# Attention with a position table on one core: exponentials turned behind the other jobs in odd slots

## The chip, the cores and the metric

One core of a Trainium2 chip runs the whole kernel. The metric is the device time of one execution in microseconds, the median of several runs. PE is the matrix engine, DVE the vector engine, ScalarE (ACT in the rows) the activation engine, POOL GpSimd, and SP the engine whose queue issues most transfers.

## What is computed

The reference is a small tower over 4 sequences of 1024 tokens with rows of 256 numbers: a token stage (embedding, 4-head attention, a small layer), an attention with 16 heads and a table of positions that depend on the content, and a layer of experts. Only the second is touched by the change. Cut to what matters:

```python
G = jax.nn.sigmoid(sim)
P = jnp.flip(jnp.cumsum(jnp.flip(G, axis=-1), axis=-1), axis=-1)
P = jnp.minimum(P, T_MAX - 1)
E = jnp.einsum('bnc,ct->bnt', q, pos_emb)
w = P - P_floor
cope = w * E_ceil + (1.0 - w) * E_floor      # E at the two positions next to P
...
sim = jnp.einsum('bid,bjd->bij', q, k) * scale
sim = sim + cope
attn = jax.nn.softmax(sim, axis=-1)
out = jnp.einsum('bij,bjd->bid', attn, v)
return out.reshape(...) @ Wout + b_out
```

## The kernel before

The attention stage (`cope_stage`) works on 32 pairs of heads (`NPAIR`), two heads of 64 numbers side by side in the 128 partitions. A pair i has 8 tiles of 128 queries, and the stage is a walk over slots (i, t), t from 0 to 7. Every engine walks the same list of slots in its own program and order, and they meet at semaphores.

What happens to a tile, n = 8i + t + 1 being the one whose scores slot (i, t) makes:

- PE, `scores(n)`: for each of the two heads e a row of 128 x 1024 scores (L703), and on the first 160 keys the correction f from the position table (L706). The two heads' scores have one PSUM buffer each, so it waits for ScalarE's copies of tile n - 1 (`s_cp`). At the first tile of a pair it waits for f as well (`s_f`). That tile's scores are made in slot 7 of the pair before.
- ScalarE, `copy(n, e)` (L903): scores to `sx`, once the exponentials of tile n - 1 have read it.
- DVE, `maxima(n)` (L1103): the negated maximum of each row, for e = 0 and e = 1.
- ScalarE, `exps(n)` (L910): the exponentials into `ex` with their sums, at the end of the slot.
- PE, `turn_exps` (L717), in the next slot: the 16 blocks of 128 x 128 exponentials are turned, as four jobs "T" of four blocks, each into one PSUM bank. ScalarE empties each into `exT` (`turned_exps`, L895).
- PE, `products` (L731), in each even slot behind the scores: exT times the values, for two tiles at once, into `pv`. It waits until the last of the eight T jobs of those tiles has been emptied. DVE's `normalise` (L1114) multiplies by the reciprocals of the sums, which `recips` (L1109) makes in slots 3 and 7, PE's job "bc" spreads over the partitions, and ScalarE copies to `rcT`.

Beside this each slot has other jobs, most of them for pair i + 2: "q" and "k" (projections, L744), "kt" (the tail keys, L767), "V" (values, L758), "gate" (L781, L784), "P" (running sums of the gates, L798 and L801, in jobs 0 to 5 made in twos), "tab" (tables of the positions, L814, in twos), and for pairs before "bc" (L826) and "out" (the output projection, L841; once for two pairs, since one weight load serves both). Each job takes one PSUM bank of three (`NB = 3`), in turn, and PE's `take(j)` waits until ScalarE has emptied the bank of the job three before it. `turns(i, t)` lists a slot's jobs, and `order` strings these lists together: the list is both the order of PE and the order in which banks go round.

DVE's other work is the hinge sum f of pair i + 1: `first_hinge` (L1071, L1075, L1078) in slot (i - 1, 7), then 22 pairs of instructions (L1087, L1092) over up to 2560 numbers a partition, dealt out to the slots (`hinge_slot`), one part ahead of the maxima and one behind. The last releases `s_f`, in slot 6.

The order within a slot before the change. PE: scores, products (even slots), the four T jobs, the others. ScalarE: in even slots copy 0, copy 1, T, T, T, T; in odd slots copy 0, T, T, copy 1, T, T; then the others; then the exponentials; in slot 4 a check of the sums (`check`, L957, L959) behind them. DVE: hinge work, reciprocals (slots 3 and 7), normalising (slots 5 and 1), maxima, hinge work, adding of output rows (`add_rows`, L1119).

SP's queue loads weights for pairs ahead, each load behind a wait for the last job that read the buffer (`number("k", ...)`, `number("V", ...)`, `number("out", ...)`). POOL makes one addition a pair, behind the copy of the tail keys.

Of the kernel before, what the change touches and what calls it, by code (L numbers as in the profile page):

```python
# [13 lines left out]
P = 128  # L14
B, S, D = 4, 1024, 256
R = B * S
T = S // P
# [5 lines left out]
NPAIR = B * H2 // 2  # L23
# [517 lines left out]
def cope_stage(nc, keep, a, saved, turned):  # L541
# [3 lines left out]
    with ExitStack() as ctx:  # L545
# [51 lines left out]
        def turns(i, t):  # L597

            jobs = []
            if 0 <= i < NPAIR:  # L600
                jobs += [("T", i, 4 * t + x, "act") for x in range(4)]
            if t == 0:
                jobs += [("bc", i - 1, 1, "act")] + [("q", i + 2, h, "act") for h in range(2)]
            elif t == 1:
                jobs += [("kt", i + 2, 0, "act"), ("V", i + 2, 0, "act")] + [("gate", i + 2, x, "act") for x in range(6)]
            elif t == 2:
                jobs += [("P", i + 2, x, "act") for x in (0, 1)] + [("out", i - 1, x, "act") for x in (2, 3) if i % 2 == 0]
            elif t == 3:
                jobs += [("P", i + 2, x, "act") for x in (2, 3, 4, 5)]
            elif t == 4:  # L610
                jobs += [("bc", i, 0, "act"), ("V", i + 2, 1, "act")]
            elif t == 5:
                jobs += [("tab", i + 2, x, "act") for x in range(4)]
            elif t == 6:
                jobs += [("out", i, x, "act") for x in (0, 1) if i % 2]
            else:
                jobs += [("k", i + 2, h, "act") for h in range(2)]
            return [j for j in jobs if 0 <= j[1] < NPAIR]

        steps = range(-2, NPAIR + 1)  # L620
# [7 lines left out]
        def number(kind, pair, x, who="act"):  # L628
            return info[(kind, pair, x, who)][1]
# [246 lines left out]
        def _(act):  # L876
# [6 lines left out]
            def full(j):  # L883
                act.wait_ge(s_fa, info[j][1])
                return bank_of(j)

            def turned_exps(j):

                _, pair, x, _ = j
                t, e, h = x // 4, x // 2 % 2, x % 2  # L890
                w = full(j)
                quarter = QUARTERS * pair + t // 2
                if t % 2 == 0 and quarter:
                    act.wait_ge(s_pv, quarter)
                nc.scalar.activation(exT[:, e, 4 * h:4 * h + 4, t % 2 * P:(t % 2 + 1) * P],  # L895
                                     w[:, :].rearrange("p (k q) -> p k q", k=4), ACT.Copy).then_inc(s_ra, 1)

            def copy(n, e):

                act.wait_ge(s_S, 2 * n + e + 1)  # L900
                if n:
                    act.wait_ge(s_exp, 2 * (n - 1) + e + 1)
                nc.scalar.activation(sx[e][:, :], score[e][:, :], ACT.Copy).then_inc(s_cp, 1)  # L903
# [9 lines left out]
            def keys(j):  # L913

                _, pair, h, _ = j
                w, kp = full(j), k[pair % 2]
                bias = pmix[:, TAIL + KIND:TAIL + KIND + 1]
                if h == 0:
                    nc.scalar.activation(kp[:, TAIL:HB], w[:, TAIL:HB], ACT.Identity, bias=bias, scale=DH ** -0.5).then_inc(s_ra, 1)
                else:  # L920
                    nc.scalar.activation(kp[:, HB:S], w[:, :], ACT.Identity, bias=bias, scale=DH ** -0.5).then_inc(s_ra, 1)

            def tail_keys(j):

                _, pair, _, _ = j
                w = full(j)
                if pair:
                    act.wait_ge(s_kt, pair)
                for e in range(2):
                    at = slice(e * DH, (e + 1) * DH)  # L930
                    nc.scalar.activation(klate[at, e * DH:e * DH + LATE], w[at, EARLY:TAIL], ACT.Copy, scale=DH ** -0.5).then_inc(s_kl, 1)
                nc.scalar.activation(kg[:, :], w[:, 0:TAIL], ACT.Copy, scale=DH ** -0.5).then_inc(s_ra, 1)

            def values(j):

                _, pair, h, _ = j
                w = full(j)
                if h == 0 and pair >= 3:
                    act.wait_ge(s_pv, QUARTERS * (pair - 2))
                nc.scalar.activation(v[pair % 3][:, 4 * h:4 * h + 4, :], w[:, :].rearrange("p (t d) -> p t d", t=4), ACT.Copy).then_inc(s_ra, 1)  # L940
# [58 lines left out]
            def other(j):  # L999

                kind, pair, x, _ = j
                if kind == "q":
                    nc.scalar.activation(q[pair % 3][:, x * HB:(x + 1) * HB], full(j)[:, :], ACT.Copy).then_inc(s_ra, 1)
                elif kind == "k":
                    keys(j)
                elif kind == "V":
                    values(j)
                elif kind == "kt":
                    tail_keys(j)
                elif kind == "gate":  # L1010
                    gates(j)
                elif kind == "P":
                    sums(j)
                elif kind == "tab":
                    table(j)
                elif kind == "out":
                    back(j)
                else:
                    spread(j)

            for i, t in slots:
                jobs = [j for j in turns(i, t) if j[3] == "act"]
                turned, others = [j for j in jobs if j[0] == "T"], [j for j in jobs if j[0] != "T"]
                n = i * T + t + 1
                more = 0 <= n < NPAIR * T
                if more:
                    copy(n, 0)
                if more and t % 2 == 0:
                    copy(n, 1)
                for j in turned[:2]:  # L1030
                    turned_exps(j)
                if more and t % 2:
                    copy(n, 1)
                for j in turned[2:]:
                    turned_exps(j)
                for j in others:
                    other(j)
                if more:
                    exps(n)
                if t == 4 and 0 <= i + 2 < NPAIR:  # L1040
                    check(i + 2)
# [12 lines left out]
        def _(dve):  # L1054
# [43 lines left out]
            def maxima(n):  # L1098

                pair, t = divmod(n, T)  # L1100
                for e in range(2):
                    dve.wait_ge(s_cp, 2 * n + e + 1)
                    nc.vector.reduce_max(nmx[:, pair % 2, t, e:e + 1], sx[e][:, :], AX, negate=True).then_inc(s_max, 1)  # L1103

            def recips(pair, h):
                dve.wait_ge(s_exp, 2 * (T * pair + HALF_TILES * (h + 1)))
                if 2 * pair + h:
                    dve.wait_ge(s_ra, number("bc", pair if h else pair - 1, 0 if h else 1))
                nc.vector.reciprocal(rc[:, :, :], ssum[:, pair % 2, h * HALF_TILES:(h + 1) * HALF_TILES, :]).then_inc(s_rc, 1)  # L1109
# [12 lines left out]
            def hinge_slot(pair, m, part):  # L1122

                if not 0 <= pair < NPAIR:
                    return
                some = PORTIONS[m]
                if m == 0 and part == 0:
                    first_hinge(pair)
                    return
                here = 0 if m == 0 else (len(some) + 1) // 2  # L1130
                for n in some[:here] if part == 0 else some[here:]:
                    hinge(pair, n)

            for i, t in slots:
                pair, m = (i + 2, 0) if t == T - 1 else (i + 1, t + 1)
                hinge_slot(pair, m, 0)
                if t == 3 and 0 <= i < NPAIR:
                    recips(i, 0)
                if t == 7 and 0 <= i < NPAIR:
                    recips(i, 1)  # L1140
                if t == 5 and 0 <= i < NPAIR:
                    normalise(i, 0)
                if t == 1 and 0 <= i - 1 < NPAIR:
                    normalise(i - 1, 1)
                n = i * T + t + 1
                if 0 <= n < NPAIR * T:
                    maxima(n)
                hinge_slot(pair, m, 1)
                if t == 7 and 0 <= i < NPAIR and i % 2:
                    if i == 1:  # L1150
                        dve.wait_ge(s_saved, 16)
                    add_rows(i, 0)
                if t == 3 and 0 <= i - 1 < NPAIR and i % 2 == 0:
                    add_rows(i - 1, 1)
            dve.wait_ge(s_seen, 2 * NPAIR)
            for c in range(3):
# [626 lines left out]
```

## Time and profile before

| | us |
|---|---|
| median of 3 runs | 4645.0 |
| lowest, highest run | 4640.03, 4655.18 |
| profiled execution, its own time | 4650.56 |
| its span | 4648.6 |
| busy in the span: PE / DVE / ScalarE | 3912.6 / 3514.4 / 2424.8 |
| mean granted clock of PE | 0.888 of full |

The attention stage begins some 540 us into the span with little work, has DVE's hinge work from 587 us on, and ends near 3890 us. Its steady part, where all kinds of jobs run, is what the rows below are of: times are from the span's start. In the timelines of the rows an "x" behind an instruction counts records that were merged into one line, the time ahead of it is theirs together, and the bracket at the end is the idle time of the engine ahead of it with what ended that. A matmul of 32-bit numbers shows as two records. In the waits, the columns are the sum in microseconds, how many, and the longest. The granted clock is 1.00 at 2.4 GHz and 0.50 at 1.2 GHz.

### The profile page before, as it was taken

The numbers are of one execution on the slowest core, as the hardware profiler recorded it, in microseconds if no ns is written. First come the engines' busy times: TensorE is split into PE (matmuls) and PEld (weight loads), VectorE is DVE, ScalarE is ACT, GpSimd is POOL, SyncE is SP. The second block draws the span as 40 slices with busy tenths as digits, with TensorE's granted clock in tenths as the row PEclk, the third lists the DMA queues.
The fourth block names the chain that finished last, engine by engine and source line by source line (L and its number), as shares of the span: only waits on it lengthen the run. The fifth ranks groups of instructions, "written<-read, shape, count | busy, mean of one in ns | idle before, by whom it ended". The sixth has DMA issues, their size and how long they took to land. (4 is left out here: it accounts for less than half of the span.)

```text
span 4648.6 us, 54736 instructions
## 1 busy us (share of the span) xinstructions
PE 3912.6 (84%) x21448; PEld 2475.2 (53%) x21448; DVE 3514.4 (76%) x3216; ACT 2424.8 (52%) x4159; POOL 183.9 (4%) x212
## 2 busy tenths in 40 slices
PE   7998459998999998999999899999899874099991
PEld 3433335655565665655656565565656554056661
DVE  3667399999999999999999999999999964000002
ACT  3455236566666666666666666666666662011110
POOL 2000000000000000000000000000000000500005
PEclk9999679888999988999989899998989996599996
DMA  2000200000000000000000000000000000222213
GB/s 58 1 10 10 69 8 5 5 5 5 6 19 4 6 6 5 5 18 7 4 7 5 5 6 18 7 5 5 5 5 10 1 3 1 86 77 72 72 45 117
DMA packets 86670, 94.19 MB, mean 20 GB/s; under 512 B 19936, under 2 KB 75168, under 8 KB 86432
## 3 DMA queue, kind: packets, MB, share of 16 engines
q1 hardware_dynamic: 76576, 61.53, 4.3%
q0 software_dynamic: 9856, 29.37, 1.9%
q8 instruction: 164, 2.69, 0.2%
q14 instruction: 74, 0.61, 0.0%
HBM read 61.52 MB, written 29.36 MB: 20 GB/s over the span
## 5 line engine op out<-in xcount | busy, mean ns | idle before, releaser
L1092 DVE TENSOR_TENSOR f<-f,tmp 128x2560 f32<-128x2560 f32 (+10 forms) x704 | 1136.3, 1614 | 24.2
L1087 DVE SCALAR_TENSOR_TENSOR tmp<-p,tab 128x2560 f32<-128x2560 f32 (+10 forms) x704 | 1137.2, 1615 | 14.6
L895 ACT ACTIVATE exT<-bank 128x512 f32<-128x512 f32 x1024 | 544.6, 609 | 289.5 <-PE bank L717 289.5
L1103 DVE TENSOR_REDUCE nmx<-sx 128x1 f32<-128x1024 f32 x512 | 603.6, 1210 | 104.7 <-ACT sx L903 100.9
L717 PE MATMUL bank<-ident,ex 128*128 128x128 f32 x4096 | 539.9, 277 | 126.0 <-ACT exT L895 112.8
L703 PE MATMUL score<-k,q 64*128 64x512 f32 x2048 | 597.5, 702 | 54.9 <-DVE f L1092 54.3
L910 ACT ACTIVATE ex<-sx,nmx 128x1024 f32<-128x1024 f32 x512 | 582.1, 1144 | 36.2 <-DVE nmx L1103 36.2
L717 PEld LDWEIGHTS bank<-ident,ex 128*128 128x128 f32 x4096 | 448.0, 141 | 223.0 <-issue 188.3
L903 ACT ACTIVATE sx<-score 128x1024 f32<-128x1024 f32 x512 | 509.7, 1022 | 88.1 <-PE score L706 86.4
L731 PE MATMUL pv<-exT,values 128*64 128x256 f32 x4096 | 472.3, 383 | 7.7 <-DVE prod L1114 6.9
L703 PEld LDWEIGHTS score<-k,q 64*128 64x128 f32 x2048 | 215.4, 219 | 296.9 <-issue 281.7
L731 PEld LDWEIGHTS pv<-exT,values 128*64 128x64 f32 x4096 | 284.2, 137 | 160.4 <-issue 31.0
L1672 DVE COPY y<-py 128x512 f32<-128x512 f32 x32 | 22.1, 691 | 436.7 <-PE py L1643 436.7
L798 PE MATMUL bank<-upto,early 128*128 128x160 f32 x1024 | 274.3, 405 | 77.0 <-ACT exT L895 48.2
L970 ACT ACTIVATE p<-bank 128x480 f32<-128x480 f32 (+1 forms) x192 | 98.0, 568 | 346.6 <-PE bank L801 346.6
L706 PEld LDWEIGHTS score<-f,ident 128*128 128x128 f32 x1024 | 153.2, 195 | 217.9 <-issue 217.9
L798 PEld LDWEIGHTS bank<-upto,early 128*128 128x128 f32 x1024 | 197.3, 248 | 102.6 <-ACT exT L895 60.8
L744 PE MATMUL bank<-hT,wqk 128*128 128x512 f32 x512 | 237.2, 606 | 5.5 <-issue 2.9
L1657 ACT ACTIVATE hT<-ph 128x512 f32<-128x512 f32 x128 | 76.4, 597 | 298.4 <-PE ph L1634 298.4
L1634 PE MATMUL ph<-xT,w 128*128 128x512 f32 x512 | 223.5, 597 | 6.6 <-DVE xT L1667 6.6
L305 ACT ACTIVATE probs<-score,nmx 128x1024 f32<-128x1024 f32 x128 | 142.4, 1113 | 165.5 <-DVE nmx L208 165.4
L1643 PE MATMUL py<-w,hT 128*128 128x256 f32 x1024 | 223.2, 380 | 5.5 <-ACT hT L1657 5.5
(171 smaller groups left out, 4209.2 us busy)
## 6 DMA issues: line engine op xcount, KB each, us to landing
w<-in_L_ffn_w SPq DMA_DIRECT2D x16, 1024.0 KB, 10.9
x<-sorted_rows SPq DMA_DIRECT2D x8, 1024.0 KB, 6.2
sorted_results<-y POOLq DMA_DIRECT2D x8, 1024.0 KB, 10.9
turned_rows<-hT SPq DMA_DIRECT2D x4, 1024.0 KB, 4.3
saved_rows<-rows SPq DMA_DIRECT2D x1, 4096.0 KB, 13.9
hT<-turned_rows SPq DMA_DIRECT2D x4, 1024.0 KB, 5.5
wqk<-in_L_attn_Wq SPq DMA_DIRECT2D x32, 128.0 KB, 2.2
wqk<-in_L_attn_Wkv SPq DMA_DIRECT2D x32, 128.0 KB, 2.4
```

What stands on the lines that cost most here:

```text
L703: last = nc.tensor.matmul(score[e][:, h * HB:(h + 1) * HB], qp[at, t * P:(t + 1) * P], kp[at, h * HB:(h + 1) * HB], start=True, stop=(h == 1))
L717: last = nc.tensor.transpose(w[:, i * P:(i + 1) * P], ex[e][:, kt * P:(kt + 1) * P], ident[:, :])
L731: last = nc.tensor.matmul(pv[at, half], v[pair % 3][:, kt, at], exT[:, e, kt, :], start=(kt == 0), stop=(kt == T - 1))
L744: last = nc.tensor.matmul(w[:, :], wqk[:, 0 if kind == "q" else 1, c, :], hT[:, c, h * HB:(h + 1) * HB], start=(c == 0), stop=(c == KC - 1))
L798: nc.tensor.matmul(ws[e][:, i * TAIL:(i + 1) * TAIL], early[:, e, tile], upto[:, 0, :], start=True, stop=False)
L895: nc.scalar.activation(exT[:, e, 4 * h:4 * h + 4, t % 2 * P:(t % 2 + 1) * P], w[:, :].rearrange("p (k q) -> p k q", k=4), ACT.Copy).then_i ...
L903: nc.scalar.activation(sx[e][:, :], score[e][:, :], ACT.Copy).then_inc(s_cp, 1)
L910: nc.scalar.activation(ex[e][:, :], sx[e][:, :], ACT.Exp, bias=nmx[:, pair % 2, t, e:e + 1], accum_out=ssum[:, pair % 2, t, e:e + 1]).then ...
L1087: chain.link(nc.vector.scalar_tensor_tensor(line.rearrange("p (c r) -> p c r", r=PER), p2[:, a0:a1, :, :].rearrange("p a t r -> p (a t) r" ...
L1092: last = nc.vector.tensor_tensor(part, part, line, ALU.add)
L1103: nc.vector.reduce_max(nmx[:, pair % 2, t, e:e + 1], sx[e][:, :], AX, negate=True).then_inc(s_max, 1)
L1634: last = nc.tensor.matmul(ph[j % 3][:, :], w1[i][:, c, f * P:(f + 1) * P], xT[:, c, h * HB:(h + 1) * HB], start=(c == 0), stop=(c == KC - 1))
```

## The change

In odd slots the T jobs stand behind the slot's other jobs instead of ahead of them. The jobs "out" 2 and 3 go from slot 2 to slot 4, and "V" 1 goes from slot 4 to between the two pairs of tables of slot 5. ScalarE copies both heads' scores first in every slot and then follows the job list, as PE does. On DVE the reciprocals go behind the maxima of slots 3 and 7, and the second addition of rows goes from slot 3 to slot 5. No instruction is added, removed or changed in size.

```diff
@@ turns(i, t)
             jobs = []
-            if 0 <= i < NPAIR:
-                jobs += [("T", i, 4 * t + x, "act") for x in range(4)]
...
             elif t == 2:
-                jobs += [("P", i + 2, x, "act") for x in (0, 1)] + [("out", i - 1, x, "act") for x in (2, 3) if i % 2 == 0]
+                jobs += [("P", i + 2, x, "act") for x in (0, 1)]
...
             elif t == 4:
-                jobs += [("bc", i, 0, "act"), ("V", i + 2, 1, "act")]
+                jobs += [("bc", i, 0, "act")] + [("out", i - 1, x, "act") for x in (2, 3) if i % 2 == 0]
             elif t == 5:
-                jobs += [("tab", i + 2, x, "act") for x in range(4)]
+                jobs += [("tab", i + 2, x, "act") for x in (0, 1)] + [("V", i + 2, 1, "act")] + [("tab", i + 2, x, "act") for x in (2, 3)]
...
+            turned = [("T", i, 4 * t + x, "act") for x in range(4)]
+            jobs = jobs + turned if t % 2 else turned + jobs
             return [j for j in jobs if 0 <= j[1] < NPAIR]
@@ ScalarE
             for i, t in slots:
-                jobs = [j for j in turns(i, t) if j[3] == "act"]
-                turned, others = [j for j in jobs if j[0] == "T"], [j for j in jobs if j[0] != "T"]
                 n = i * T + t + 1
                 more = 0 <= n < NPAIR * T
-                if more:
-                    copy(n, 0)
-                if more and t % 2 == 0:
-                    copy(n, 1)
-                for j in turned[:2]:
-                    turned_exps(j)
-                if more and t % 2:
-                    copy(n, 1)
-                for j in turned[2:]:
-                    turned_exps(j)
-                for j in others:
-                    other(j)
+                for e in range(2 if more else 0):
+                    copy(n, e)
+                for j in turns(i, t):
+                    turned_exps(j) if j[0] == "T" else other(j)
                 if more:
                     exps(n)
@@ DVE
                 hinge_slot(pair, m, 0)
-                if t == 3 and 0 <= i < NPAIR:
-                    recips(i, 0)
-                if t == 7 and 0 <= i < NPAIR:
-                    recips(i, 1)
...
                 if 0 <= n < NPAIR * T:
                     maxima(n)
+                if t == 3 and 0 <= i < NPAIR:
+                    recips(i, 0)
+                if t == 7 and 0 <= i < NPAIR:
+                    recips(i, 1)
                 hinge_slot(pair, m, 1)
...
-                if t == 3 and 0 <= i - 1 < NPAIR and i % 2 == 0:
+                if t == 5 and 0 <= i - 1 < NPAIR and i % 2 == 0:
                     add_rows(i - 1, 1)
```

## Rows read from the trace of the kernel before

**Rows 1.** Windows, a double pair: length, PE, PEld, DVE, ACT, POOL, clock, DMA, GB/s

```profile
1904.00:2105.40 201.40, 184.21 (x1122) 120.32 (x1120) 191.97 (x137) 130.39 (x227) 1.19 (x2) 0.91 0.04 11
```

**Rows 2.** Waits of DVE, 664 to 3700 us: sum, how many, longest

```profile
DVE nmx L1103 <- ACT sx L903: 75.9, 121, 1.5
DVE rc L1109 <- ACT ex L910: 20.7, 15, 1.6
```

**Rows 3.** Waits of DVE in the double pair

```profile
DVE nmx L1103 <- ACT sx L903: 4.8, 8, 1.1
DVE rc L1109 <- ACT ex L910: 1.4, 1, 1.4
```

**Rows 4.** Groups by line, ScalarE, 664 to 3700 us

```profile
L910 ACT ACTIVATE ex<-sx,nmx 128x1024 f32<-128x1024 f32 x482 | 547.7, 1143 | 2.0 <-DVE nmx L1103 2.0
```

**Rows 5.** Timeline of DVE, the maxima of slot 7 of an odd pair

```profile
2078.03 1.22 DVE L1103 TENSOR_REDUCE nmx<-sx 128x1 f32<-128x1024 f32 x1 [0.65 <-ACT sx L903]
2079.92 1.22 DVE L1103 TENSOR_REDUCE nmx<-sx 128x1 f32<-128x1024 f32 x1 [0.67 <-ACT sx L903]
```

**Rows 6.** Waits of PE in the double pair

```profile
PE bank L717 <- ACT exT L895: 7.0, 8, 2.1
PE bank L798 <- ACT exT L895: 3.2, 4, 1.3
PE bank L814 <- ACT exT L895: 2.5, 2, 1.3
PE bank L798 <- ACT p L970: 1.6, 2, 0.8
PE bank L758 <- ACT exT L895: 1.4, 2, 0.7
PE bank L814 <- ACT tab L980: 1.3, 2, 0.6
```

**Rows 7.** Timeline of PE, values of slot 4, slot 5, start of slot 6

```profile
2046.87 2.05 PE L758 MATMUL bank<-wv,hT 128*128 128x128 f32 x16
2048.85 1.99 PE L703 MATMUL score<-k,q 64*128 64x512 f32 x8
...
2054.95 0.63 PE L717 MATMUL bank<-ident,ex 128*128 128x128 f32 x4 [2.06 <-ACT exT L895]
2056.84 2.02 PE L814 MATMUL bank<-pmix,q 64*128 64x96 f32 x16 [1.26 <-ACT exT L895]
2059.50 2.03 PE L814 MATMUL bank<-pmix,q 64*128 64x96 f32 x16 [0.64 <-ACT tab L980]
2061.28 3.00 PE L703 MATMUL score<-k,q 64*128 64x512 f32 x8
```

**Rows 8.** Timeline of ScalarE in the same slot 5

```profile
2053.32 1.00 ACT L903 ACTIVATE sx<-score 128x1024 f32<-128x1024 f32 x1
...
2058.87 0.87 ACT L980 ACTIVATE tab<-bank 128x384 f32<-128x384 f32 x2 [1.69 <-PE bank L814]
```

**Rows 9.** Windows, two stretches at a low clock in one pair (columns as rows 1)

```profile
2029.00:2039.00 10.00, 9.19 (x37) 5.96 (x36) 9.86 (x7) 4.11 (x8) 0.00 (x0) 0.52 0.01 2
2056.60:2063.40 6.80, 5.92 (x38) 4.78 (x40) 6.63 (x7) 3.33 (x8) 0.00 (x0) 0.50 0.00 0
```

**Rows 10.** Timeline of DVE, then of PE, where an even pair's f is ready

```profile
1973.50 0.24 DVE L1092 TENSOR_TENSOR f<-f,tmp 128x80 f32<-128x80 f32 x1
1973.84 2.82 DVE L1071 SCALAR_TENSOR_TENSOR f<-p,tab 128x2560 f32<-128x2560 f32 x1
...
1978.06 1.17 DVE L1103 TENSOR_REDUCE nmx<-sx 128x1 f32<-128x1024 f32 x1
...
1973.99 1.99 PE L703 MATMUL score<-k,q 64*128 64x512 f32 x8 [0.19 <-DVE f L1092]
```

**Rows 11.** Timeline where the last pair's f is ready

```profile
3784.12 3.48 PE L703 MATMUL score<-k,q 64*128 64x512 f32 x8 [9.78 <-DVE f L1092]
...
3789.17 1.22 DVE L1103 TENSOR_REDUCE nmx<-sx 128x1 f32<-128x1024 f32 x1 [5.19 <-ACT sx L903]
```

## The prediction

> **What bounds the kernel now.** I read the windows first. One double pair (an even and an odd one) takes 201.4 us. In it DVE is busy 191.97 us, PE 184.21 and ScalarE 130.39 [rows 1]. So DVE is nearly full, and PE looks nearly full too, but at a granted clock of 0.91. Next come DVE's waits. From 664 to 3700 us, about 30 of the 32 pairs, DVE waited 75.9 us for ScalarE's score copies (121 times) and 20.7 us for exponentials ahead of its reciprocals (15 times) [rows 2]; in one double pair 4.8 and 1.4 us, together 6.2 [rows 3]. It waits for nothing else there. Two loops therefore run side by side. DVE's own loop, without waits, would be 201.4 - 6.2 = 195.2 us for a double pair. The loop through PE and ScalarE (scores, copies, turns, exponentials) takes the whole 201.4 us and is what bounds the stage. ScalarE waited for DVE's maxima 2.0 us in all of the 3036 [rows 4], so DVE hardly ever holds it back.
>
> Why is PE's loop so long? PE's waits in the same double pair sum to 17.1 us, all for ScalarE to empty one of the three banks [rows 6]. Slot 5 shows the pattern. PE turns three banks of exponentials right behind its scores. ScalarE reaches them late (its copy starts at 2053.32 [rows 8]), so PE's fourth turn waits 2.06 us, the table jobs wait 1.26 us more, and then 0.64 us for a table copy [rows 7]. The granted clock falls to 0.52 and 0.50 in two stretches of each pair, behind such waits [rows 9].
>
> **The change, part by part.** The instructions stay the same in number and size; only their order on PE, ScalarE and DVE moves, and no transfer is added.
>
> (1) Odd slots, PE: other jobs first, turns last. The other jobs need no exponentials of this slot, so they run while ScalarE does its exponentials and copies. What goes of PE's waits in a double pair [rows 6]: the eight waits of the fourth turn, 7.0; of the 3.2 ahead of the sums the two in slot 3, 2.5 (1.3 each, the longest); the 2.5 ahead of the tables; the 1.4 ahead of the values; and the 1.3 between tables, which is worked out anew below. Together 14.7. Some 2.3 stay: the 0.7 left of the 3.2, and the 1.6 that the sums wait for the sums before them.
>
> (2) Slot 5 anew, with 0 at the start of PE's scores, which is 2048.85 in the slot shown. Scores take 2.7, to 2.7; tables 0 and 1 take 2.0, to 4.7; the values, 2.0 [rows 7], to 6.7. ScalarE starts its copies at 4.5 (2053.32); two of 1.00, a little overlapped, take 1.9, so to 6.4; both tables, 0.87 [rows 8], to 7.2. (From there it is ahead of PE, as a bank's copy takes it 0.5 to 0.6 us.) Tables 2 and 3 find their banks at about 7.3, a wait of 0.6, and end at 9.3. The four turns follow, some 0.5 us each (the fourth shows as 0.63), with about 0.2 of waiting: 11.6. The slot took 12.4 (2048.85 to 2061.28) and did not have the 2.0 us of values in it, which come from slot 4.
>
> (3) Slots 1, 3 and 7 in the same way. In slot 1 the gates wait for the tail keys, which ScalarE now copies behind both score copies: 0.1. In slot 3 the turns follow the last sums with 0.3 between them. In slot 7 nothing. New waits in a double pair: 2 x (0.8 + 0.1 + 0.3) = 2.4. PE's loop falls by 14.7 - 2.4 = 12.3, to 189.1 us, with the clock as it is. That is under DVE's 195.2, with 6 us in hand. If the two low stretches of a pair disappeared, PE would be earlier still, but that is worth nothing beyond DVE's loop.
>
> (4) The turns now end the odd slot, and the next even slot's products need the last of them copied. Between lie the scores, 2.7 us, and the copy takes 0.6: nothing. The cover is those scores; without it it would be 0.7 us four times a pair.
>
> (5) The second score copy moves ahead of two turned copies in odd slots. DVE's second maximum then stops waiting, 0.67 us in the case shown [rows 5]; it is one of the eight such waits in the 4.8 of rows 3, so nothing is added to the sum. The two turned copies behind it come 0.9 later, which is in the slot times above.
>
> (6) The reciprocal goes behind the maxima. The 1.4 us that it waited for exponentials [rows 3] was mostly a wait for ScalarE to get to the copy; DVE waited 0.65 us more for that right behind it [rows 5]. Its consumer, the spreading of reciprocals, is the next slot's: nothing. What is queued behind it on DVE is the hinge work, 0.13 us later, and that time was spent before too.
>
> (7) Output jobs and the row addition go two slots later in even pairs. Slot 2 loses 3.65 us of PE work and slot 4 gains it; the rows are added in slot 5. SP's next load of output weights waits for that job and comes two slots later; it is used in the next odd pair's slot 6, over 100 us on. The values' load moves by one slot and is used in the next pair's slot 1. POOL's one addition a pair waits for the tail keys' copy, which stands no later in ScalarE's order than before. Nothing for all of these.
>
> **What is late next.** With DVE as the bound, PE runs into the one thing that it takes from DVE at once: slot 7's scores need the finished hinge sum f. It already waited for it 0.19 us in the even pair [rows 10]. Behind f DVE has 4.2 us of own work, from 1973.74 to 1977.93 (the reciprocal of 0.13 moves away). Scores at full clock have their first half ready some 2.4 us after their start, and a copy takes 1.0, so with the 0.25 us from f to PE it is 3.7 after f: no wait. But a PE that has idled starts slowly. The last pair with hinge work shows it: PE waited 9.78 us for f, its scores then took 3.48 instead of 1.99, and DVE's maximum began 5.05 us behind their start [rows 11], 5.3 behind f. Against 4.2 that leaves DVE waiting 1.1 us. How long will PE idle there? What it has in hand must be waited somewhere: 6 us in a double pair with the clock as it is, about 12 if the two low stretches of each pair go. Even pairs have no output job in slot 6, 3.65 us less, so 4 to 7 us fall to them and 1 to 5 to odd ones. I take a low clock in all even and most odd pairs, 15 x 1.1 x 1.8 = 30 us. The ends are 0, if the clock holds, and the case of half clock throughout: the first half is then ready 4.8 after the start instead of 2.4, a wait of 1.9, and 15 x 2 x 1.9 = 57. I take 30, by the nearest row.
>
> The Trainium skill's page "TensorE: Matmul & The Clock Gate", in "HAM oscillation", warns that an engine idling between bursts is throttled again and starts each burst cold. By its rule every pair would lose that 1.1 us, 33 us in all.
>
> **The sum.** 96.6 us of DVE's waits [rows 2], less 1.2 that the start of the stage keeps, less 30: 65 us. Start-up and the last pair, where PE has few other jobs, I take as unchanged; by working its odd slots through, the two orders end within 0.2 us. The profiled execution took 4650.6 us around a span of 4648.6, and the median is 4645.0; 4645 - 65 = 4580 us.
>
> **Rivals.**
> A, the forecast: DVE bounds the stage, and what is left is the wait in slot 7. 4550 (no rest) to 4607 (57 left). Chance 0.68.
>
> B, PE's clock eats the gain. ScalarE's part of slot 5 is later in odd pairs, as its exponentials then wait for DVE, so PE still idles there, and the sums in slot 3 are work behind which the clock fell. With low stretches in slots 3, 5 and 7 together, DVE waits 1 to 2.5 us a pair: 30 to 75 of the 95 us stay. 4600 to 4625. For it: both stretches are there now [rows 9]. Against it: the waits ahead of them shrink from 2.1 to 0.3 in slot 3 and from 4.0 to 0.8 in slot 5. Chance 0.17. The same page's "second HAM failure mode" says that short idles from cycling through PSUM banks make the clock swing; by it this is the outcome.
>
> C, no change: the waits on banks only change their places, since three banks still couple PE and ScalarE, so PE's loop stays near 201. 4631 to 4659. Against it: slot 5 worked through. Chance 0.09.
>
> D, slower: other jobs in odd slots fill the three banks ahead of ScalarE's copies, PE stops there for longer than it did, and the clock falls in all four odd slots. A stretch is 6.8 to 10 us at half clock, so it costs 3.4 to 5. Two more of them a pair are 7 to 10 us against 6.2 gained on PE's loop; it decides from 1.5 more a pair on. At 8.7 the loop gains 2.5 a pair over now: 4645 + 30 x 2.5 = 4720. Chance 0.06.
>
> **How the numbers follow.** A measurement here tells 0.3%, 14 us, from no change. A and B are faster: 0.85; C 0.09; D 0.06. The likeliest time is 4580; the range goes from 4548, just under the 4550 at which all waits go, to 4622, near the end of B, which leaves out C and D and little more.
>
> **What would show it.** DVE's waits for ScalarE in the stage fall from 96.6 to about 30 us, all in slot 7; none at the reciprocals; a double pair takes 197 us. PE's waits for ScalarE's banks fall to 5 us a double pair, and new ones for f appear, 4 to 7 us in even and 1 to 5 in odd pairs. ScalarE's waits for DVE's maxima rise from almost nothing. It is wrong if DVE still waits in slots 4 to 6, if PE's waits on banks stay over 12 us, or if the clock has more than two low stretches in a pair.

## The result and the profile after

The changed kernel takes 4581.48 us (median of 4 runs, 4573.94 to 4583.26) against 4644.81 of the kernel before: a ratio of 0.9858, 95% interval 0.9838 to 0.9877, so 63 us less. Forecast were 4580 and faster. The profiled execution is the fastest of the four, 4573.94 us around a span of 4572.3.

To see where the time went I measure the stage itself, from the last instruction of DVE's first `first_hinge` to that of its 32nd. These are the timeline rows of DVE that begin and end it, of the kernel before:

```profile
591.01 0.50 DVE L1078 TENSOR_REDUCE seen<-tmp 128x1 f32<-128x336 f32 x1
...
3686.40 0.50 DVE L1078 TENSOR_REDUCE seen<-tmp 128x1 f32<-128x336 f32 x1
```

and of the changed one (its lines stand ten higher):

```profile
580.84 0.50 DVE L1068 TENSOR_REDUCE seen<-tmp 128x1 f32<-128x336 f32 x1
...
3617.44 0.50 DVE L1068 TENSOR_REDUCE seen<-tmp 128x1 f32<-128x336 f32 x1
```

The stage shrank from 3095.4 to 3036.6 us, by 58.8. The other 17.5 us by which the two spans differ lie ahead of it (10.2) and behind it (7.3). Nothing was changed ahead of it. Behind the mark the last two pairs still run in the new order, but they take as long as before (177.4 us before, 178.6 changed); the rest is the layer of experts, where nothing was changed. In the profiles of this study the stage begins anywhere between 580.8 and 599.2 us, so single times carry noise from outside the stage; below I give both. A second profile of the changed kernel has 3037.6.

DVE's waits in the changed kernel, 660 to 3640 us (sum, how many, longest), which answer to [rows 2]:

```profile
DVE nmx L1093 <- ACT sx L903: 44.4, 28, 1.9
```

The 20.7 us at the reciprocals are gone, and of 121 waits at the maxima 28 are left, 44.4 us. All of them are in slot 7. PE's waits in one double pair (1742.5 to 1939), against [rows 6]:

```profile
PE score L703 <- DVE f L1082: 12.6, 2, 8.6
PE bank L814 <- ACT tab L980: 5.8, 2, 3.7
PE bank L798 <- ACT p L970: 1.6, 2, 0.8
PE bank L781 <- ACT kgate L932: 0.8, 2, 0.4
PE bank L798 <- ACT exT L895: 0.7, 2, 0.3
```

The waits of the turns for their banks, 7.0 us, do not appear any more. Waits for banks came to 17.0 and are 8.9, and a new wait for f, 12.6 us, has taken the place of what was saved: PE now waits for DVE. ScalarE does so as well; its waits, 660 to 3640 us, against the 2.0 of [rows 4]:

```profile
ACT ex L910 <- DVE nmx L1093: 105.6, 45, 4.9
```

A window of the changed kernel, with the columns of [rows 1]: PE is busy for less, at a granted clock of 0.95 where it was 0.91.

```profile
1742.55:1940.39 197.84, 176.19 (x1123) 115.13 (x1121) 191.30 (x137) 130.63 (x226) 2.53 (x2) 0.95 0.02 6
```

What is left in slot 7 shows in the timelines of PE and then of DVE. The first score line is behind an even pair, the other one behind an odd pair:

```profile
1739.17 3.79 PE L703 MATMUL score<-k,q 64*128 64x512 f32 x8 [8.65 <-DVE f L1082]
1742.89 1.43 PE L706 MATMUL score<-f,ident 128*128 128x160 f32 x4
...
1837.21 3.52 PE L703 MATMUL score<-k,q 64*128 64x512 f32 x8 [3.97 <-DVE f L1082]
```

```profile
1738.68 0.24 DVE L1082 TENSOR_TENSOR f<-f,tmp 128x80 f32<-128x80 f32 x1
...
1744.95 2.35 DVE L1093 TENSOR_REDUCE nmx<-sx 128x1 f32<-128x1024 f32 x2 [1.90 <-ACT sx L903]
...
1842.49 2.35 DVE L1093 TENSOR_REDUCE nmx<-sx 128x1 f32<-128x1024 f32 x2 [1.41 <-ACT sx L903]
```

f is finished at 1738.92, PE starts the scores 0.25 us later and takes 3.79 us instead of 1.99, and DVE, done with its own work behind f, waits 1.90 us for the copy.

### The profile page after: what moved, and what is told of

Its sections match the earlier page's. It is cut to its first block and busy times, and to the rows that moved or that the text cites. A ratio compares the mean times of both kernels' runs of the same rounds, so it can differ in the third digit from the quotient of the medians.

```text
span 4572.3 us, 54796 instructions
## 1 busy us (share of the span) xinstructions
PE 3785.6 (83%) x21448; PEld 2392.3 (52%) x21448; DVE 3504.5 (77%) x3216; ACT 2432.0 (53%) x4159; POOL 196.9 (4%) x212
## 5 line engine op out<-in xcount | busy, mean ns | idle before, releaser
L703 PE MATMUL score<-k,q 64*128 64x512 f32 x2048 | 561.3, 670 | 226.4 <-DVE f L1082 226.4
L903 ACT ACTIVATE sx<-score 128x1024 f32<-128x1024 f32 x512 | 495.8, 1027 | 199.8 <-PE score L706 199.3
L717 PE MATMUL bank<-ident,ex 128*128 128x128 f32 x4096 | 573.2, 291 | 23.8 <-ACT exT L895 11.9
L717 PEld LDWEIGHTS bank<-ident,ex 128*128 128x128 f32 x4096 | 482.3, 150 | 149.5 <-issue 112.8
L703 PEld LDWEIGHTS score<-k,q 64*128 64x128 f32 x2048 | 194.8, 202 | 426.2 <-issue 426.2
L798 PE MATMUL bank<-upto,early 128*128 128x160 f32 x1024 | 208.7, 328 | 39.3 <-ACT p L970 27.4
L706 PE MATMUL score<-f,ident 128*128 128x160 f32 x1024 | 219.3, 337 | 0.0
L1633 PEld LDWEIGHTS py<-w,hT 128*128 128x128 f32 x1024 | 193.9, 190 | 38.2 <-ACT hT L1647 12.1
```

The costliest lines, as they stand in the source:

```text
L703: last = nc.tensor.matmul(score[e][:, h * HB:(h + 1) * HB], qp[at, t * P:(t + 1) * P], kp[at, h * HB:(h + 1) * HB], start=True, stop=(h == 1))
L706: nc.tensor.matmul(score[e][:, 0:TAIL], ident[:, :], fp[:, :, e * T + t, :], start=False, stop=True).then_inc(s_S, 1)
L717: last = nc.tensor.transpose(w[:, i * P:(i + 1) * P], ex[e][:, kt * P:(kt + 1) * P], ident[:, :])
L1633: last = nc.tensor.matmul(py[j % 3][:, k * D:(k + 1) * D], hT[:, f, t * P:(t + 1) * P], w2[i][:, f, :], start=(f == 0), stop=(f == FC - 1))
```

## Experiments

The theory: the loop through PE and ScalarE bounds before, the turns' place (the turns are the T jobs) shortens it, DVE bounds after, and the rest is the path from f through slow scores. The rivals: DVE's waits were on the path and the reorderings on ScalarE and DVE gained the time; or the banks still couple PE and ScalarE; or the rest has another cause than the clock. "Stage" is the length defined above, read from one profile of each kernel. The ratios are to the kernel before as it ran beside each of them, with medians of 4644.8 to 4649.7 us; so a difference between two of the medians is good to a few microseconds only.

| kernel | median us | ratio to before (95%) | stage us | DVE's waits, about 660 to 3640 |
|---|---|---|---|---|
| before | 4644.8 | 1 | 3095.4 | 96.6 (664 to 3700) |
| changed | 4581.5 | 0.9858 (0.9838 to 0.9877) | 3036.6 | 44.4 |
| changed_again | 4581.1 | 0.9852 (0.9840 to 0.9865) | 3037.6 | 45.5 |
| recips_only | 4648.3 | 0.9999 (0.9989 to 1.0010) | 3094.8 | 94.5 |
| copies_only | 4665.6 | 1.0041 (1.0025 to 1.0057) | 3120.4 | 123.8 |
| turns_only | 4576.5 | 0.9841 (0.9828 to 0.9853) | 3026.0 | 29.1 |
| dealt_as_before | 4592.4 | 0.9882 (0.9866 to 0.9897) | 3041.5 | 48.8 |
| recips_ahead | 4589.4 | 0.9871 (0.9856 to 0.9886) | 3037.1 | 42.1 |
| f_waited_late | 4538.7 | 0.9759 (0.9743 to 0.9774) | 2993.0 | none |
| ballast | 4558.0 | 0.9803 (0.9789 to 0.9818) | 3008.8 | 15.6 |
| ballast_more | 4547.1 | 0.9784 (0.9770 to 0.9797) | 2999.7 | 6.5 |
| before_f_late | 4634.0 | 0.9965 (0.9952 to 0.9977) | 3079.0 | 80.2 |
| before_few_hinges | 4609.7 | 0.9915 (0.9895 to 0.9936) | 3085.3 | not compared |
| after_few_hinges | 4258.7 | 0.9160 (0.9139 to 0.9181) | 2729.5 | not compared |

**The two loops.** In both kernels most of DVE's hinge work is left out from the third pair on, which leaves the loop through PE and ScalarE to itself:

```diff
             def hinge(pair, n):
 
+                if pair >= 2 and n < len(HINGES) - 1:
+                    return
                 l, a0, a1 = HINGES[n]
```

> The kernel before with all but the first and the last hinge pair of instructions left out on DVE from the third pair on (some 66 us of DVE work a pair less; the correction f is wrong). It shows the loop of PE and ScalarE alone. Theory (that loop bounds before): the double pair stays at 199 to 202 us and the time at 4620 to 4645. Rival (DVE bounds before already): several hundred us less.

> The changed kernel with the same DVE work left out (the correction f is wrong). Theory: PE's loop is 180 to 189 us a double pair, so the time falls by 15 x (8 to 17) us to 4330 to 4460. Rival (banks still couple PE and ScalarE, and the loop only moved with DVE): it stays within 20 us of 4581.

The windows of one double pair, first of the kernel before with few hinges:

```profile
1769.53:1970.93 201.40, 184.20 (x1122) 120.27 (x1120) 52.93 (x53) 130.27 (x227) 1.05 (x2) 0.91 0.02 6
```

then of the changed one with few hinges:

```profile
1731.84:1906.93 175.09, 168.77 (x1122) 110.13 (x1121) 51.75 (x52) 129.60 (x227) 1.04 (x2) 1.00 0.02 7
```

DVE is busy 53 us instead of 192, and the double pair before still takes 201.40 us, to the hundredth what it takes in [rows 1]. The loop of PE and ScalarE bounds it. In the changed kernel that loop alone takes 175 to 178 us in the double pairs of the stage, under the 180 to 189 that I expected; in the window shown the clock is 1.00, and I had worked with it as it was. The whole changed kernel with few hinges takes 4259 us and so falls by 323 us, more than the 4330 to 4460 expected, for the same reason. The rival of coupled banks fell.

As a whole the kernel before with few hinges takes 4610 us, under the 4620 to 4645 expected. Its stage is only 10 us shorter; the rest lies behind the stage's last mark (927 us to the end of the span instead of 962). There, in the last pair but one, PE has few other jobs, and DVE's hinge work did bound the kernel before: from the mark to the last pair's first scores it took 97.7 us, with 9.78 us of waiting for f at the end [rows 11], and without that work 66.5.

**The parts alone.** The kernel before with one part each:

```diff
# recips_only, DVE
-                if t == 3 and 0 <= i < NPAIR:
-                    recips(i, 0)
...
                     maxima(n)
+                if t == 3 and 0 <= i < NPAIR:
+                    recips(i, 0)
...
# copies_only, ScalarE
-                if more and t % 2 == 0:
+                if more:
                     copy(n, 1)
...
-                if more and t % 2:
-                    copy(n, 1)
```

> The kernel before with the reciprocals behind the maxima and nothing else. Theory (the loop through PE and ScalarE bounds the stage before the change): no change, 4645 within 5 us; DVE's 20.7 us of waits at the reciprocals turn into waits at the maxima. Rival (DVE's waits are themselves on the path, so a wait removed is time gained): up to 15 us less.

> The kernel before with ScalarE copying both heads' scores first in odd slots too, PE's order as it was. Theory: DVE's second maximum stops waiting, but the first turned copies come 0.9 us later and PE's fourth turn with them, four times a pair; that lies on the loop that bounds, so it is slower, 4645 + 32 x 4 x (0.5 to 0.9) = 4710 to 4760. Rival (DVE's waits count): 4610 to 4630.

The reciprocals alone do nothing: their 20.7 us moved to the maxima, which now wait 94.5. A wait taken from DVE at one place comes back at the next, and the rival falls here. Copying both scores first is slower by 0.41%, 19 us, where I expected 65 to 115. The wait that I named doubled. These are PE's waits, 660 to 3640 us, of that kernel:

```profile
PE bank L717 <- ACT exT L895: 209.6, 118, 3.0
PE bank L798 <- ACT p L970: 23.5, 29, 0.8
PE bank L798 <- ACT exT L895: 20.1, 58, 0.4
PE bank L814 <- ACT tab L980: 18.3, 29, 0.7
PE bank L814 <- ACT exT L895: 7.7, 23, 0.3
```

In the kernel before, the fourth turn waited some 105 us over the stage, but the sums, the tables and the values then 3.2, 2.5 and 1.4 us a double pair [rows 6], 15 times 7.1 or 107 us. Here sums and tables wait 27.8 and the values not at all: what PE waits for more at the turn, it waits for less at the next jobs. The balance is 26 us, close to the 25.0 by which the stage grew. I had counted the first and not the second. The rival forecast a gain; but DVE's waits did not fall here, they rose from 96.6 to 123.8 us, so its condition was not met, and `recips_only` speaks against it more directly.

`turns_only` is the other side: the kernel before with the T jobs behind the others in odd slots and ScalarE following PE, output and values jobs and reciprocals where they were.

```diff
-            if 0 <= i < NPAIR:
-                jobs += [("T", i, 4 * t + x, "act") for x in range(4)]
...
+            turned = [("T", i, 4 * t + x, "act") for x in range(4)]
+            jobs = jobs + turned if t % 2 else turned + jobs
...
+                for j in turns(i, t):
+                    turned_exps(j) if j[0] == "T" else other(j)
```

> The kernel before with the turns behind the other jobs in odd slots and ScalarE following PE's order, and neither the new dealing nor the reciprocals' move. Theory: this is the whole of the change that counts, 4585 to 4597. Rival (dealing and reciprocals each add to it): 4600 to 4610.

> The changed kernel as it is, on the same chip as turns_only and before_f_late, to set them against it. Expected: 4578 to 4584. If it lies at 4587 to 4592, the 8 us by which the kernel with the reciprocals ahead stood over it were the chip's.

It has the whole gain and more: 4576.5, under what either theory or rival gave, and a stage of 3026.0 us, 11 shorter than the changed kernel's. The times' intervals (0.9828 to 0.9853 and 0.9840 to 0.9865) overlap, and the stage is from one profile; the stages and DVE's waits (29.1 and 45.5) point the same way. So the gain is that of the turns' place, with ScalarE's order that goes with it, and the other parts of the change add nothing to it.

**The other parts taken back.** From the changed kernel, once the dealing of jobs ("out" 2 and 3 back in slot 2, "V" 1 in slot 4, the row addition in slot 3), once the place of the reciprocals:

```diff
# dealt_as_before
-                jobs += [("bc", i, 0, "act")] + [("out", i - 1, x, "act") for x in (2, 3) if i % 2 == 0]
+                jobs += [("bc", i, 0, "act"), ("V", i + 2, 1, "act")]
...
-                jobs += [("tab", i + 2, x, "act") for x in (0, 1)] + [("V", i + 2, 1, "act")] + [("tab", i + 2, x, "act") for x in (2, 3)]
+                jobs += [("tab", i + 2, x, "act") for x in range(4)]
```

> The changed kernel with the output jobs, the second values job and the row addition in the slots of before. Theory (DVE bounds the changed kernel, and PE has 12 us a double pair in hand): the new dealing is worth little, 4581 to 4595. Rival (the dealing evens out slots that PE bounds): the longer slot 2 of even pairs (3.65 us) makes DVE wait in slot 3, 4600 to 4625.

> The changed kernel with the reciprocals ahead of the maxima again. Theory: they no longer wait, because DVE runs late enough behind the exponentials, and in slot 7 their 0.13 us then lies under the wait for the copy: 4577 to 4582. Rival (their place was needed): the 1.35 us wait returns in odd pairs, 15 x 1.35 = 20 us more, 4600.

Both stages are within 5 us of the changed one's. The kernel with the reciprocals ahead came out 8 us over the changed kernel as a time, which neither theory nor rival had, but its stage is the same (3037.1 against 3036.6 and 3037.6), its reciprocals never wait, and `changed_again` stayed at 4581.1; so the 8 us are outside the stage. They may be no difference at all: the two kernels' ratios, 0.9871 (0.9856 to 0.9886) and 0.9858 (0.9838 to 0.9877), have intervals that overlap, and `changed_again` ran on another chip than the kernel with the reciprocals ahead, so it can't say whether the 8 us were that chip's. What the two parts do together (3026.0 with both as before, 3041.5, 3037.1 and 3036.6 otherwise) follows DVE's waits in slot 7, 29, 49, 42 and 44 us. Why slot 7 comes out better in one of them I did not settle.

**What is left: from f to the copy.** PE's scores need f only for the small product that adds it. So the wait can go behind the scores:

```diff
                     pe.wait_ge(s_kt, pair + 1)
-                    pe.wait_ge(s_f, pair + 1)
...
+                if t == 0:
+                    pe.wait_ge(s_f, pair + 1)
                 for e in range(2):
                     nc.tensor.matmul(score[e][:, 0:TAIL], ident[:, :], fp[:, :, e * T + t, :],
                                      start=False, stop=True).then_inc(s_S, 1)
```

> The changed kernel with PE's wait for f moved from ahead of the first scores of a pair to behind them, ahead of the small product that adds f. Theory (what is left of DVE's waits, 44 us, is the time from f through slow scores to the copy): behind f only that product of at most 1.4 us and the copy of 1.0 remain, under DVE's own 4.2 us; the wait goes, 4581 - 44 = 4537, a double pair 194 to 195 us. Rival (the copy in slot 7 is late for another reason, ScalarE's exponentials): 4575 to 4581.

4538.7 us: 43 us under the changed kernel, at 0.9759 of before, and DVE waits nowhere in 660 to 3640. Timeline of PE, then of DVE, in slot 7 behind an even pair:

```profile
1731.03 1.44 PE L707 MATMUL score<-f,ident 128*128 128x160 f32 x4 [7.17 <-DVE f L1083]
```

```profile
1735.15 2.35 DVE L1094 TENSOR_REDUCE nmx<-sx 128x1 f32<-128x1024 f32 x2
```

PE still waits 7.17 us, but only the small product is behind that wait, and DVE's maximum has no bracket any more. So what is left is the path from f through the scores. Are those scores slow because of their length or because of a low clock? `ballast` leaves the wait for f ahead of the scores and keeps PE busy in front of it, repeating scores into buffers that are overwritten:

```diff
+                if t == 0:
+                    if pair:
+                        pe.wait_ge(s_cp, 2 * n)
+                    for again in range((3 if pair % 2 else 1) if pair else 0):
+                        for h in range(2):
+                            for e in range(2):
+                                at = slice(e * DH, (e + 1) * DH)
+                                nc.tensor.matmul(score[e][:, h * HB:(h + 1) * HB], qp[at, 0:P],
+                                                 kp[at, h * HB:(h + 1) * HB], start=True, stop=True)
+                    pe.wait_ge(s_f, pair + 1)
```

> The changed kernel in which PE, while it would idle for f, makes the same scores over and over into the buffers that it overwrites afterwards: 3 rounds of 2 us ahead of odd pairs, 1 round ahead of even ones; the wait for f and all scores behind it stay. Theory (the low clock makes those scores slow): with PE busy ahead of f the scores take 2.0 and not 3.5 to 3.8 us, the copy is there 3.7 us behind f, under 4.2, and DVE's waits nearly go: 4537 to 4550. Rival (the scores' length, not the clock, makes the wait, or the extra work delays the first scores): 4575 to 4600.

> As ballast, with 5 rounds of repeated scores ahead of odd pairs instead of 3. In ballast the scores ahead of which PE had idled 0.41 us took 1.99, and those ahead of which it still idled 4.20 us took 3.79, with a DVE wait of 1.70. Theory (the idle time ahead of the scores sets their clock): 5 rounds leave under 1 us of idle, both kinds of pairs then have scores of 2.0 and no DVE wait: 4536 to 4545. Rival (the scores behind odd f are slow for another reason): 4555 to 4560.

`ballast`, timeline of PE, behind an even and behind an odd pair, and then the one wait of DVE's that goes with the first:

```profile
1745.28 3.79 PE L712 MATMUL score<-k,q 64*128 64x512 f32 x8 [4.20 <-DVE f L1091]
...
1843.11 1.99 PE L712 MATMUL score<-k,q 64*128 64x512 f32 x8 [0.41 <-DVE f L1091]
```

```profile
1751.06 2.35 DVE L1102 TENSOR_REDUCE nmx<-sx 128x1 f32<-128x1024 f32 x2 [1.70 <-ACT sx L912]
```

The windows of these two stretches (length, PE, clock, DMA, GB/s) have the granted clock:

```profile
1745.28:1749.07 3.79, 3.79 (x9) 0.50 0.02 4
1843.11:1845.10 1.99, 1.99 (x9) 1.00 0.01 4
```

The same eight records, the same kind of wait ahead of them, in one execution: 3.79 us at a clock of 0.50, behind 4.20 idle, and a DVE wait of 1.70; or 1.99 us at 1.00, behind 0.41 idle, and no wait. `ballast` took 4558.0 us, 8 over the range expected and 17 under the rival's, and 15.6 us of DVE's waits stayed. `ballast_more`, with 5 rounds, leaves 5 waits and 6.5 us; 4547.1 is 2 us over the range expected. In it the scores took 1.99 behind all waits for f of 0.3 to 1.9 us, and the two groups in the stage that were still slow (3.61 and 3.35) had 3.19 us of idle ahead. So the low clock makes the rest. The rivals of both fell.

The length of the wait alone does not settle the clock, though. In `ballast` scores took 3.57 us behind 1.87 of idling and 1.99 behind 1.79, and in `turns_only` 1.99 behind 3.92.

One sum ties these kernels together. From mark to mark, DVE's busy time and its waits make up the stage but for 50 to 51 us: 2942.1 + 44.4 + 50.1 = 3036.6 in the changed kernel, 2945.8 + 29.1 + 51.0 in `turns_only`, 2942.4 + 15.6 + 50.7 in `ballast`, 2942.0 + 0 + 51.1 in `f_waited_late`. With DVE as the bound, each microsecond of its waits that goes is one of the stage's.

> The kernel before with PE's wait for f ahead of the small product instead of ahead of the scores, the edit that gained about 43 us on the changed kernel. Theory (PE and ScalarE bound before, PE waited for f 0.2 us at most there): nothing, 4640 to 4650. Rival (f was on the path before as well): 4600 to 4635.

The same edit on the kernel before gained 0.35%, 15 us against the 4649.4 of the kernel before beside it (stage 16.4 shorter), where I expected nothing; the rival's range held it. Its waits for DVE, 660 to 3640, show that the PE loop is still the bound:

```profile
DVE nmx L1104 <- ACT sx L904: 50.1, 69, 1.4
DVE rc L1110 <- ACT ex L911: 30.1, 14, 2.6
```

The waits for f that it took away from PE between 700 and 3700 us came to 4.1 us in eleven places, most of them 0.19 as in [rows 10], so moving them was worth more than their length. The mean granted clock over the stage rose from 0.90 to 0.91 with it. That the clock carried the gain is likely and not shown.

## Why the prediction was right, and where it was not

- What bounds before: shown by `before_few_hinges`. What bounds after: shown by `after_few_hinges` (197.8 us a double pair fall to 175 to 178) and by `f_waited_late`.
- Parts (1) and (3), PE's loop: down, as said, and by more than the 12.3 us a double pair (201.4 to 175 alone); the low clock is gone there too. PE's waits for banks were to fall to 5 us a double pair and are 8.9, still under the 12 that would have spoken against the forecast.
- Part (2), slot 5: wrong in size, and it accounts for most of that. The wait ahead of tables 2 and 3, put at 0.6 us, is 2.9 on average (5.8 in the double pair above). One reason is that ScalarE's exponentials of slot 4 now wait for DVE, 2.3 us in each odd pair, which the slot's sum left out although rival B names it. In `after_few_hinges`, where DVE holds almost nothing back, the wait is still 1.5; why that is over 0.6 I did not settle. It cost nothing, as PE had more in hand than it lost.
- Part (5): it did not matter in the sum, but done alone it costs 19 us; what hides it is the new place of the turns.
- Parts (6) and (7): nothing in the stage for each by itself, as said (0.5 and 4.9 us); undoing both together gives 11 us, which the prediction had not.
- What is late next: right in place and kind. Idle ahead of f was put at 4 to 7 and 1 to 5 us and is 8.65 and 3.97. The rest was put at 30 us and is 44 to 46: this term was mis-sized. I took 1.1 us from the last pair's scores, which took 3.48 us [rows 11]; behind even pairs they mostly take 3.79 and DVE waits 1.9, behind odd pairs it mostly waits 1.4.
- The sum: some 50 us of waits went instead of 65. Two things that I had not counted made up for it, and that 4580 was met so closely is luck. DVE's busy time in the stage fell by 9.3 us too (2951.5 to 2942.1), for a reason that I did not look for: with its waits from mark to mark (93.9 to 44.4) that makes the 58.8 us of the stage. Some 5 us more of the 63 come from outside the stage.
- Rival B: DVE waits only in slot 7, and the double pair shown has a clock of 0.95, so it fell. Its range was not what its figures give: 30 to 75 us of waits that stay mean 4580 to 4625, not 4600 to 4625. Measured were 44 us of such waits, inside B's figures too; what tells A from B is where they lie. C and D are outside the measured time.
- The page "TensorE: Matmul & The Clock Gate" of the Trainium skill, in "HAM oscillation", has each burst behind a wait for a transfer start cold. By that rule, as the prediction used it, all pairs lose. The trace agrees for 28 of the first 31 pairs; in the other three the scores took 1.99 us behind waits of 3.20 to 3.22. By the same page's "second HAM failure mode" (short idles that swing the clock) the prediction had most of the gain not coming; the clock over the stage rose instead, from 0.90 to 0.93.

## What to carry to other kernels

When two loops run side by side and their waits are small, leave out most of one engine's work and look at the period: if it stays to the hundredth, that engine is not the bound, however busy. Work that an engine can do without the late operand belongs ahead of the wait for it; here moving one wait behind four products was worth as much as two thirds of the whole reordering. And a wait of PE's can have two prices, its length and the clock of what stands behind it.

## What the runs showed of the hardware

The same scores took 1.99 us at a full clock and 3.79 us behind 4.20 us of idling, and in `ballast_more`, where PE was kept busy with discarded products, they took 1.99 behind idles of up to 1.9 us. In `ballast` one group took 3.57 behind 1.87. A wait of some 3.2 us came out either way: behind 3.20 to 3.22 us the scores of the changed kernel took 1.99, behind 3.19 us those of `ballast_more` 3.61. Leaving out most of DVE's work changed PE's clock from 0.95 to 1.00 over a double pair of the changed kernel, and left it at 0.91 in the one before.
